# Splitting the output projection's layernorm into four column pieces, and normalising input tiles one ahead instead of two

### What does this kernel compute?

```python
def _layernorm(x, axis=-1, eps=1e-5):
    m = jnp.mean(x, axis=axis, keepdims=True)
    v = jnp.var(x, axis=axis, keepdims=True)
    return (x - m) / jnp.sqrt(v + eps)

x = L0_attn_hidden_states                       # (4, 2048, 2048) f32
# attention: 16 heads, low-rank q and kv (rank 64), rope on 64 dims;
# it ends with  out.reshape(b, s, 16 * 64) @ wo   (wo: 1024 x 2048)
x = x + _layernorm(attn(_layernorm(x), wq_a, ..., wo))
# ffn: x @ W.T + b, plus a top-2 gated sum of 8 rank-16 adapters
x = x + _layernorm(ffn(_layernorm(x), W, b, lora_A, lora_B, gate_w, gate_b))
```

### What was edited?

In stage 1, `lnb` has two buffers instead of three, only tile 0 is normalised ahead of the loop, and `p1_front(rt)` handles statistics and layernorm of tile rt+1 instead of rt+2. In stage 3 the matmuls go column group by column group, each with its eight contraction steps; each group is a buffer of its own for the waits and is followed by its statistics. The normalise and the residual add are done in four pieces of 512 columns, in turn, each add waiting for its normalise. The feed-forward's layernorm (`emit_ln`) stays as it was.

```diff
--- before.py
+++ after.py
@@ -236,7 +236,7 @@
             wqkva_b = E1(nc.sbuf_tensor("wqkva_b", [128, RT_F * 192], BF16))
             wkvbv_b = E1(nc.sbuf_tensor("wkvbv_b", [64, NH * 64], BF16))
             xtmp = [E1(nc.sbuf_tensor(f"xtmp{i}", [128, D], F32)) for i in range(3)]
-            lnb = [E1(nc.sbuf_tensor(f"lnb{i}", [128, D], BF16)) for i in range(3)]
+            lnb = [E1(nc.sbuf_tensor(f"lnb{i}", [128, D], BF16)) for i in range(2)]
             slab = [E1(nc.sbuf_tensor(f"slab{i}", [128, D], BF16)) for i in range(2)]
             prj = [E1(nc.sbuf_tensor(f"prj{i}", [128, 192], BF16)) for i in range(2)]
             sqs = [E1(nc.sbuf_tensor(f"sqs{i}", [128, 64], F32)) for i in range(2)]
@@ -324,10 +324,10 @@
                       lambda e, i2=i2: e.bn_aggr(mv[i2][:, :], st6[i2][:, :]))
 
             def ln1_apply(rt):
-                xb = tb[rt % 3] if False else xtmp[rt % 3]
+                xb = xtmp[rt % 3]
                 i2 = rt % 2
                 xB = B(f"xtmp{rt % 3}")
-                lnB = B(f"lnb{rt % 3}")
+                lnB = B(f"lnb{i2}")
                 mvB, r0B, nbB = B(f"mv{i2}"), B(f"rstd{i2}"), B(f"nbias{i2}")
                 P.run("act", [mvB, B("eps"), r0B], [r0B],
                       lambda e, i2=i2: e.activation(rstd[i2][:, :], mv[i2][:, 1:2],
@@ -340,31 +340,29 @@
                           nbias[i2][:, :], mv[i2][:, 0:1], -1.0, rstd[i2][:, :],
                           ALU.mult, ALU.mult))
                 P.run("act", [xB, r0B, nbB], [lnB],
-                      lambda e, i2=i2, i3=rt % 3, xb=xb: e.activation(
-                          lnb[i3][:, :], xb[:, :], AF.Identity,
+                      lambda e, i2=i2, xb=xb: e.activation(
+                          lnb[i2][:, :], xb[:, :], AF.Identity,
                           bias=nbias[i2][:, 0:1], scale=rstd[i2][:, 0:1]))
 
             ln1_stats(0)
             ln1_apply(0)
-            ln1_stats(1)
-            ln1_apply(1)
 
             def p1_front(rt):
                 i2 = rt % 2
-                lnB = B(f"lnb{rt % 3}")
-                if rt + 2 < RT_F:
-                    ln1_stats(rt + 2)
+                lnB = B(f"lnb{i2}")
+                if rt + 1 < RT_F:
+                    ln1_stats(rt + 1)
                 if rt + 3 < RT_F:
                     emit_x_dma(rt + 3)
                 for bi in range(4):
                     half = bi % 2
 
-                    def mmT(e, bi=bi, half=half, i3=rt % 3):
+                    def mmT(e, bi=bi, half=half):
                         for t in range(4):
                             tt = bi * 4 + t
                             inst = e.matmul(
                                 psP[:, half * 512 + t * 128:half * 512 + (t + 1) * 128],
-                                lnb[i3][:, tt * 128:(tt + 1) * 128],
+                                lnb[i2][:, tt * 128:(tt + 1) * 128],
                                 ident_b[:, :], start=True, stop=True)
                         return inst
                     P.run("pe", [lnB, B("ident")], [B(f"psP{half}")], mmT)
@@ -378,8 +376,8 @@
                               lambda e, bi=bi, half=half: e.tensor_copy(
                                   slab[i2][:, bi * 512:(bi + 1) * 512],
                                   psP[:, half * 512:(half + 1) * 512]))
-                if rt + 2 < RT_F:
-                    ln1_apply(rt + 2)
+                if rt + 1 < RT_F:
+                    ln1_apply(rt + 1)
 
             def p1_back1(rt):
                 i2 = rt % 2
@@ -781,24 +779,44 @@
                 if q + 1 < RT_O:
                     wo_xre_dma(q + 1)
 
-                def mmWO(e, q=q, qb=qb):
-                    for p in range(8):
-                        for c in range(4):
+                for c in range(4):
+                    def mmWO(e, q=q, qb=qb, c=c):
+                        for p in range(8):
                             inst = e.matmul(
                                 psW[qb][:, c * 512:(c + 1) * 512],
                                 woL[p][:, q * 128:(q + 1) * 128],
                                 wo_b[:, p * D + c * 512:p * D + (c + 1) * 512],
                                 start=(p == 0), stop=(p == 7),
                                 skip_group_check=True)
-                    return inst
-                P.run("pe", [B("wo_b")] + [B(f"woL{p}") for p in range(8)],
-                      [B(f"psW{qb}")], mmWO)
-                emit_ln(qb, B(f"psW{qb}"), psW[qb][:, :],
-                        lambda i, qb=qb: psW[qb][:, i * 512:(i + 1) * 512],
-                        B(f"psW{qb}"), psW[qb][:, :])
-                P.run("dve", [B(f"xre{qb}"), B(f"psW{qb}")], [B(f"xre{qb}")],
-                      lambda e, qb=qb: e.tensor_tensor(xre[qb][:, :], xre[qb][:, :],
-                                                       psW[qb][:, :], ALU.add))
+                        return inst
+                    P.run("pe", [B("wo_b")] + [B(f"woL{p}") for p in range(8)],
+                          [B(f"psW{qb}b{c}")], mmWO)
+                    P.run("dve", [B(f"psW{qb}b{c}")], [B(f"st6b{qb}_{c}")],
+                          lambda e, c=c, qb=qb: e.bn_stats(
+                              st6b[qb][:, c * 6:(c + 1) * 6],
+                              psW[qb][:, c * 512:(c + 1) * 512]))
+                P.run("dve", [B(f"st6b{qb}_{i}") for i in range(4)], [B(f"mvb{qb}")],
+                      lambda e, qb=qb: e.bn_aggr(mvb[qb][:, :], st6b[qb][:, :]))
+                P.run("act", [B(f"mvb{qb}"), B("eps")], [B(f"rstdb{qb}")],
+                      lambda e, qb=qb: e.activation(rstdb[qb][:, :], mvb[qb][:, 1:2],
+                                                    AF.Ln, bias=eps_b[:, 0:1]))
+                P.run("act", [B(f"rstdb{qb}")], [B(f"rstdb{qb}")],
+                      lambda e, qb=qb: e.activation(rstdb[qb][:, :], rstdb[qb][:, :],
+                                                    AF.Exp, scale=-0.5))
+                for c in range(4):
+                    P.run("dve", [B(f"psW{qb}b{c}"), B(f"mvb{qb}"),
+                                  B(f"rstdb{qb}")], [B(f"psW{qb}b{c}")],
+                          lambda e, c=c, qb=qb: e.tensor_scalar(
+                              psW[qb][:, c * 512:(c + 1) * 512],
+                              psW[qb][:, c * 512:(c + 1) * 512],
+                              mvb[qb][:, 0:1], rstdb[qb][:, 0:1],
+                              ALU.subtract, op1=ALU.mult))
+                    P.run("dve", [B(f"xre{qb}"), B(f"psW{qb}b{c}")],
+                          [B(f"xre{qb}")],
+                          lambda e, c=c, qb=qb: e.tensor_tensor(
+                              xre[qb][:, c * 512:(c + 1) * 512],
+                              xre[qb][:, c * 512:(c + 1) * 512],
+                              psW[qb][:, c * 512:(c + 1) * 512], ALU.add))
                 if q >= RT_O - 2:
                     cadd = P.cnt["sdv"]
                 P.run("pool", [B(f"xre{qb}")], [B(f"xmid{q}")],
```

### Where does the old version spend its time?

One profiled execution on the slowest core, in us unless ns is written; L12 is line 12 of the kernel. 1 busy time (PEld: TensorE's weight loads), 2 busy tenths in 40 slices (PEclk: granted clock), 3 DMA queues, 4 the chain that ended last, 5 costly groups with the idle time before them and its releaser, 6 DMA issues.

```text
span 824.1 us, 9738 instructions; the slowest of 8 cores (814.9 to 824.1 us)
## 1 busy us (share of the span) xinstructions
PE 606.0 (74%) x3056; PEld 284.0 (34%) x3056; DVE 412.1 (50%) x694; ACT 405.4 (49%) x585; POOL 40.8 (5%) x67
## 2 busy tenths in 40 slices
PE   0265667739988888898888887874761649999991
PEld 0154545503333333333333332331221534444440
DVE  1556565263444444444444442484887661534543
ACT  0567777517788888878888886021123310000000
POOL 2700000010000000000000000210000000000000
PEclk9996556558999999999999999886785789999996
DMA  8924330059900000000000000896444101233231
GB/s 176 245 105 148 108 118 37 0 76 167 167 1 1 1 1 1 1 0 2 1 1 0 1 2 1 187 209 211 183 156 161 44 1 26 103 153 153 103 148 57
DMA packets 15585, 67.02 MB, mean 81 GB/s; under 512 B 5800, under 2 KB 5808, under 8 KB 9392
## 3 DMA queue, kind: packets, MB, share of 16 engines
q0 software_dynamic: 10624, 32.85, 17.8%
q1 hardware_dynamic: 4912, 33.56, 11.6%
HBM read 65.70 MB, written 16.78 MB: 100 GB/s over the span
## 4 chain that ended last, share of the span: by engine, by line
PE 48%; DVE 23%; DMA 10%; ACT 9%; issue 8%; DVEq 1%; POOL 0%; ACTq 0%; POOLq 0%; SPq 0%
PE psF L1033 14%; PE psO L629 6%; PE psS L643 6%; PE psO L632 6%; PE psS L646 4%; DMA wqkva_b<-wqkva 3%; PE psC L391 3%; DMA xmid<-xre 2%; DMA Wt<-wt 2%; DVE woL L616 2%; DVE recB L613 2%; DMA ktwt_b<-ktwt 2%; ACT den_r L676 2%; DVE st6b L756 2%; DVE st6c L810 2%
## 5 line engine op out<-in xcount | busy, mean ns | idle before, releaser
L651 ACT ACTIVATE eS<-psS 128x1024 bf16<-128x1024 f32 x256 | 247.3, 1022 | 54.4 <-PE psS L646 52.0
L1033 PE MATMUL psF<-Wt,lnT 128*128 128x512 bf16 x512 | 113.1, 382 | 0.7 <-DVE xaT L952 0.7
L643 PE MATMUL psS<-QX,cT 128*128 128x512 bf16 x256 | 99.9, 390 | 11.9 <-ACT eS L651 9.9
L629 PE MATMUL psO<-eS,V 128*65 128x512 bf16 x256 | 97.6, 381 | 5.1 <-DVE woL L616 5.1
L646 PE MATMUL psS<-QX,cT 128*128 128x512 bf16 x256 | 100.0, 391 | 0.0
L632 PE MATMUL psO<-eS,V 128*65 128x512 bf16 x256 | 97.4, 381 | 0.0
L787 PE MATMUL psW<-wo_b,woL 128*128 128x512 bf16 x256 | 69.7, 441 | 32.1 <-DVE xre L800 28.6
L365 PE MATMUL psP<-ident_b,lnb 128*128 128x128 bf16 x256 | 31.1, 289 | 68.8 <-ACT slab L373 35.8
L761 ACT ACTIVATE rstdb<-mvb,eps_b 128x1 f32<-128x1 f32 x16 | 4.7, 294 | 152.9 <-DVE mvb L759 134.3
L1033 PEld LDWEIGHTS psF<-Wt,lnT 128*128 128x128 bf16 x512 | 49.7, 98 | 63.3 <-issue 5.5
L756 DVE BATCH_NORM_STATS2 st6b<-psF 128x6 f32<-128x512 f32 x32 | 19.9, 686 | 67.6 <-PE psF L1049 67.6
(11 more groups left out here) (124 smaller groups left out, 738.1 us busy)
## 6 DMA issues: line engine op xcount, KB each, us to landing
xtmp<-x_full SPq DMA_DIRECT2D x16, 1024.0 KB, 4.8
Wt<-wt POOLq DMA_DIRECT2D x16, 512.0 KB, 19.7
xre<-x_full SPq DMA_DIRECT2D x8, 1024.0 KB, 5.8
xmid<-xre POOLq DMA_DIRECT2D x8, 1024.0 KB, 4.1
xre<-xmid SPq DMA_DIRECT2D x8, 1024.0 KB, 4.8
out<-xre POOLq DMA_DIRECT2D x8, 1024.0 KB, 4.1
wo_b<-wo POOLq DMA_DIRECT2D x1, 4096.0 KB, 30.3
wqkva_b<-wqkva POOLq DMA_DIRECT2D x1, 768.0 KB, 21.5
```

The source lines that it names most:

```text
L629: e.matmul(psO[0:65, 0:512], Vsb[kt][:, h * 65:(h + 1) * 65], eS[kb][:, 0:512], start=(kt == 0), stop=(kt == RT_F - 1), skip_group_check=True)
L643: e.matmul(psS[ks][:, 0:512], cT[:, kt * 128:(kt + 1) * 128], QX[hb][:, 0:512], start=True, stop=True)
L651: lambda e, kb=kb, ks=ks: e.activation(eS[kb][:, :], psS[ks][:, 0:1024], AF.Exp, scale=SCALE))
L1033: inst = e.matmul(psF[qb][:, c * 512:(c + 1) * 512], lnT2[q][:, t * 128:(t + 1) * 128], Wt_sb[t][:, c * 512:(c + 1) * 512], start=(t == 0) ...
```

### How long did it take before?

| what | us |
|---|---|
| time, median of 3 runs | 825.05 (823.91 to 825.35) |
| the profiled execution's own time | 825.59 |
| its span, slowest core (4) | 824.1 |
| TensorE busy (matmul) | 606.0 (74%) |
| VectorE busy | 412.1 (50%) |
| ScalarE busy | 405.4 (49%) |
| L787 matmuls of stage 3, busy; idle before them | 69.7; 32.1 |
| L365 transposes of stage 1, busy; idle before them | 31.1; 68.8 |
| L756 statistics on VectorE, idle before them | 67.6 |
| starts of ScalarE's L399 square of three tiles running, late in stage 1 (a layernorm lies between the first two alone) | 136.13, 143.77, 150.71 |

### Faster or slower?

Run time went up by 0.83%.

The changed kernel takes 832.18 us (median of 10 runs, 829.84 to 833.18), the kernel before, measured beside it, 824.9 us (823.52 to 826.44). The ratio is 1.0083, 95% interval 1.0071 to 1.0095: 6.8 us or 0.8% slower.

A forecast was written before the change was run, and what follows sets the result against it. VectorE was taken to set the pace in the output projection, 12.43 us a tile; 1.9 + 5.0 - 0.5 + 0.7 = +7.1 us gave about 832.2, predicted as 832.0 us, range 827.5 to 836.5.

The forecast's parts named there:

- Early statistics win nothing: Stage 3, first tile: three of four statistics hidden beside TensorE, about 1.9 us, swallowed by VectorE's 8.73 us wait for xre.
- A pair of pieces costs more than its share: Stage 3, VectorE: normalise and add in 512-column pieces take 5.6 to 6.2 us a tile against 4.91, say 1.0 more.
- the overlap assumed: Stage 3, VectorE: normalise, add and 0.1 wait, less some overlap, make 1.4 to 1.55 us a pair of pieces.
- The 0.5 us taken off: Stage 3, later tiles: five times 1.0 us, less the 0.46 us that the fifth tile waited before the change.
- Pieces held behind the load: Stage 3, tile waiting for xre: the add of piece 0 blocks pieces 1 to 3, so 1.9 us of normalising follow the load.
- Lookahead of one tile costs only 0.7 us in the drain: Stage 1: transposes stay covered; one row tile more carries its layernorm in the drain, 7.6 us against 6.9, +0.7 us.
- +6.4 for stage 3: Output projection: 1.9 us behind the load plus 5.0 for five later tiles, less 0.5 for a wait.

### Why the prediction came out right, though two of its terms were wrong

The forecast was 832.0 us, 7.1 us slower, and 832.18 was measured. The main cause of the slowdown is the splitting of normalise and add into eight pieces on VectorE, which sets the pace of the output projection. With the stage 3 of the change alone the kernel was 1.21% (10.0 us) slower; with normalise and add made whole again, the grouped matmuls and early statistics kept, it was level with the kernel before (ratio 1.001, 0.9998 to 1.0021).

- *Early statistics win nothing.* Right, for a reason that the forecast put too loosely. It said that the wait for the third tile's residual rows, behind a crowded DMA, would swallow the 1.9 us gained at the first tile. With early statistics and whole normalises and adds the first tile came 1.8 us earlier, and that wait grew from 6.4 to 9.4 us (medians of the cores). The residual rows are loaded into the buffer of the first tile, whose store, though ready, stood in GpSimd's queue behind loads of weights on every core and then took 20 us or more to land.
- *A pair of pieces costs more than its share.* Right in mechanism, too small in size. The forecast had 0.7 to 1.3 us a tile and took 1.0; it was 6.29 against 4.91 us, 1.38. Nearly all of it is in the instructions themselves: four normalises of 0.82 us and four adds of 0.69, against 2.42 and 2.29, are 1.33 more. These and the wait of 0.1 before each add were estimated well. What failed was the choice of a middle value and the overlap assumed: a normalise starts 0.92 us ahead of its add, and the next normalise 0.6 us behind that add. With all four normalises before the adds 0.24 us of the 1.38 were saved. Over five tiles the miss is 1.9 us. The 0.5 us taken off, for a wait in the kernel before that would vanish, held: with the changed stage 3 alone these five tiles took 6.5 us more, not 5 x 1.38 = 6.9.
- *Pieces held behind the load.* Right, and the largest loss in a single tile. The add of piece 0 waits for the load and three normalise pieces stand behind it in VectorE's queue: 5.36 us after the load instead of 2.39, 3.0 more. With the adds placed behind all normalises it was 3.17. The forecast had 1.9 us for this, called it the fourth tile (it is the third; only so are there five tiles behind it, as the forecast counted) and left out what that tile's own splitting costs, 1.1 us.
- *Lookahead of one tile costs only 0.7 us in the drain.* The step that failed. The drain, the last tiles without a new layernorm among them, did cost about 1.0 us (19.1 against 18.1 us from ScalarE's fourth-last square to its last). But the steady rhythm was looked at, and not the start. With the stage 1 of the change alone the kernel was 0.37% (3.1 us) faster. Two things were found at the start. Loads of x asked for further ahead competed with the load of wqkva, the weight of the first projection: with two of them held back and three buffers kept, the kernel gained 0.22%. And VectorE, told to take the statistics of tile 3 before it evicted tile 1, waited 3.1 to 5.5 us, depending on the core, for tile 3's load and kept TensorE waiting. With that order mended as well the gain was 0.35%, but its interval overlaps that of the hold alone, and the end of stage 1 came only 0.2 us earlier (163.7 against 163.9 us, and 161.0 with the change's own stage 1). So the competition of the loads is shown; what the order in VectorE's queue is worth in time, and what the rest of the gain is, stays open.

In sum: the forecast was +6.4 for stage 3 and +0.7 for stage 1; measured were +10.0 and -3.1. Of the 3.6 us missed in stage 3, 1.9 are the size of the pieces and 1.1 the tile that waits for the load; the rest is not traced. Errors of 3.6 and 3.8 us cancelled. That the forecast came within 0.2 us is luck; with one of the two errors alone it would have been off by almost 4 us, though still in its range. The forecast of either half alone, 831.6 and 825.9 us on the 825.2 us of those runs, lies outside what was measured for it (835.2 us, 833.5 to 836.8, and 822.1 us, 821.2 to 823.0).

What the queues did here is what the Trainium skill says in "PSUM — Partial Sum Buffer", section "Engine vs sequencer instructions": the queues of ScalarE, VectorE and GpSimd are strictly first in, first out. This case agrees twice: VectorE waited 9.99 us for the residual rows in the changed kernel with three ready normalise pieces behind, and 3.91 us for a tile of x in the kernel before with an eviction behind that became ready meanwhile. On the size of the pieces, the Trainium skill's "VectorE: DVE Perf Modes", in its section on the errata of SBUF-source operations, gives an fp32 add as (N+151)/0.96 ns, 691 and 2291 for 512 and 2048 columns, and says that many small tiles pay the fixed part each time. The trace agrees, with 0.69 and 2.29 us, though one operand of these adds lies in PSUM.

### What carries over to other kernels?

Splitting work on the engine that sets the pace costs its fixed part again for every piece; here that was 1.3 us a tile of 12.4, and it could have paid only where that engine had been waiting. A step that comes earlier wins nothing while what it releases stands in a queue behind something else: here the store of the first tile, behind loads of weights. Before putting steps "in turn", ask which of them waits for a load, since everything behind it in the same queue waits too, ready or not. More lookahead is not free either: here it asked in the first microseconds for data that competed with what all waited for, and put the wait for a far tile ahead of work on a near one.

### What did the runs show that had not been expected?

A normalise piece out of and into PSUM (128x512) takes 0.82 us, 0.13 more than an add of the same columns; four of them back to back start 0.72 us apart (575.68 to 578.57 for four), and the instruction behind an add starts 0.61 us after it (560.29 to 560.90). So where nothing has to be waited for, the queue hides about 0.1 us of each piece and no more; an instruction that waits for the one before it, by a semaphore, starts 0.1 us after its end (586.96 + 0.82 to 587.88). Four adds in a row that name the same buffer start 0.79 us apart, four statistics of the same size that do not wait for one another 0.60 (2.49 us for four of 0.70).

And loads of x tiles (1 MB each) asked for while wqkva (768 KB) was under way delayed it. From issue to landing wqkva took 20.0 us in the kernel before, 17.7 with two loads held, and 15.4 in the changed kernel (medians of the cores, one execution each; single cores from 13.7 to 21.7).
